# A state-space scan: channels on the partitions, the gate in half tiles ahead of use, the skip term tile by tile on VectorE

## The diff under test

In the scan y now stands with channels on the partitions, two heads to a tile of 128, four tiles in a slot. The operands of the diagonal and the state's products change sides for that, z needs no transposes, and the decay of the state's part comes as rows broadcast by DMA instead of a column per token. The gate is multiplied in parts of 128 channels and 512 tokens, four slots ahead, and kept in a buffer (`sgate`). The gating of a slot and its low part move to the slot behind, ahead of the taps. D is a column per tile: VectorE multiplies and adds it in four instructions of 128 columns (`add_skip`), and GpSimd's product with D goes. The squares can't be summed along the free axis any more: ScalarE squares, GpSimd adds the four tiles and the steps (`square_sum`), and TensorE sums over the partitions at the end (`square_total`). B and C have three buffers, so that the copy of both at each group's end goes.

```diff
+        gate_wh = t("gate_wh", [128, XT, KT, 128], F32R)
+        gate_wl = t("gate_wl", [128, XT, KT, 128], F32R)
+        sgate = t("sgate", [128, XT, TOK])
...
+        dskip = t("dskip", [128, HSTEPS, XT])
+        row_decay = t("row_decay", [128, HC])
...
+        def part_of(p):
+            return p // NCH, (p % NCH) // XT, p % XT
+
+        def part_tokens(p):
+            half = part_of(p)[1]
+            return slice(half * 512, half * 512 + 512)
+
+        def p_part(p):
+            if p < XT:
+                return psum[:, (3, 4, 7, 5)[p], :]
+            if p >= PARTS - XT:
+                return psum[:, p % 2, :]
+            return p_gate
...
+            def load_row_decay(hs, c):
+                for j in range(2):
+                    src = exp_d[c, hs * HH:(hs + 1) * HH, :].rearrange("(a j) l -> j a l", j=2)[j, :, :]
+                    sp.dma_start(by_tile(row_decay[64 * j:64 * j + 64, :]), src.partition_broadcast(64)
+                                 ).then_inc(sem["decay_in"], 16)
...
+            def square_sum(m, c, first_hs):
+                pool.wait_ge(sem["ysq"], m + 1)
+                pool.tensor_tensor(y[:, 0:256], y[:, 0:256], y[:, 256:512], ALU.add).then_inc(sem["sq_half"], 1)
+                pool.wait_ge(sem["sq_half"], m + 1)
+                if first_hs:
+                    pool.tensor_tensor(ssq[:, c, :], y[:, 0:128], y[:, 128:256], ALU.add).then_inc(sem["ssq"], 1)
+                    return
+                pool.tensor_tensor(y[:, 0:128], y[:, 0:128], y[:, 128:256], ALU.add).then_inc(sem["sq_tile"], 1)
+                pool.wait_ge(sem["sq_tile"], m - NCH + 1)
+                pool.tensor_tensor(ssq[:, c, :], ssq[:, c, :], y[:, 0:128], ALU.add).then_inc(sem["ssq"], 1)
...
-                            skip_added(pool, hs - 1 if c == 0 else hs, n - 1, (c - 1) % NCH)
-                        else:
-                            pool.wait_ge(sem["unit_l"], PRE + 1)
-                        pool.tensor_tensor(heads(xskip[:, :]), heads(xtok[:, :]), per_head(dskip[half][:, :]),
-                                           ALU.mult).then_inc(sem["xskip"], 1)
+                            square_sum(n - 1, (c - 1) % NCH, n <= NCH)
...
+            def gate_tanh(p):
+                hs, half, i = part_of(p)
+                act.wait_ge(sem["gate_ready"], p + 1)
+                if p == XT - 1:
+                    act.wait_ge(sem["exp_out"], 16)
+                if hs > 0:
+                    act.wait_ge(sem["z"], NCH * (hs - 1) + XT * (half + 1))
+                act.activation(sgate[:, i, part_tokens(p)], p_part(p), ACT.Tanh, scale=0.5).then_inc(sem["gate_tanh"], 1)
...
             def z_high(m):
-                act.wait_ge(sem["ztr"], m + 1)
-                act.activation(zt_h[:, :, :].rearrange("p a n -> p (a n)"), p_tr, ACT.Copy).then_inc(sem["zh"], 1)
+                act.wait_ge(sem["z"], m + 1)
+                act.activation(zt_h[:, :, :], by_tile(z[:, :]), ACT.Copy).then_inc(sem["zh"], 1)
...
+                            if not (first and half == 0 and c == 1):
+                                act.wait_ge(sem["outp"], n - 1)
+                            z_high(n - 1)
                             square(n - 1)
...
+            def add_skip(src, par, hs, c):
+                for i in range(XT):
+                    ic = slice(i * CHUNK, (i + 1) * CHUNK)
+                    mm = dve.scalar_tensor_tensor(y[:, ic], xch[par][:, i, chunk_cols(c)], dskip[:, hs, i:i + 1],
+                                                  src[:, ic], ALU.mult, ALU.add)
+                return mm
+
             def finish_y(m, c, hs, start):
                 dve.wait_ge(sem["ydiag"], m + 1)
                 if c == 0:
-                    dve.wait_ge(sem["xskip"], m + 1)
                     if not start:
-                        dve.wait_ge(sem["ysq"], m)
-                    dve.tensor_tensor(y[:, :], p_ydiag, xskip[:, :], ALU.add).then_inc(sem["y"], 1)
+                        dve.wait_ge(sem["ssq"], m)
+                    add_skip(p_ydiag, hs % 2, hs, c).then_inc(sem["y"], 1)
                 else:
-                    dve.wait_ge(sem["y_sum"], 7 * hs + c)
+                    dve.wait_ge(sem["y_skip"], 7 * hs + c)
                     dve.tensor_tensor(y[:, :], y[:, :], p_ydiag, ALU.add).then_inc(sem["y"], 1)
+
+            def gated(m, c):
                 dve.wait_ge(sem["y"], m + 1)
-                dve.wait_ge(sem["gate_silu"], m + 1)
-                dve.tensor_tensor(zg[:, :], y[:, :], zg[:, :], ALU.mult).then_inc(sem["z"], 1)
+                dve.wait_ge(sem["gate_silu"], NCH * (m // NCH) + XT * (c // XT + 1))
+                if m > 0:
+                    dve.wait_ge(sem["zl"], m)
+                dve.tensor_tensor(by_tile(z[:, :]), by_tile(y[:, :]), sgate[:, :, chunk_cols(c)], ALU.mult
+                                  ).then_inc(sem["z"], 1)
 
             def z_low(m):
                 dve.wait_ge(sem["zh"], m + 1)
-                dve.tensor_tensor(zt_l[:, :, :].rearrange("p a n -> p (a n)"), p_tr,
-                                  zt_h[:, :, :].rearrange("p a n -> p (a n)").bitcast(F32), ALU.subtract).then_inc(sem["zl"], 1)
+                if m > 0:
+                    dve.wait_ge(sem["outp"], m)
+                dve.tensor_tensor(zt_l[:, :, :], by_tile(z[:, :]), zt_h[:, :, :].bitcast(F32), ALU.subtract
+                                  ).then_inc(sem["zl"], 1)
+
+            def gate_silu(p):
+                i = part_of(p)[2]
+                dve.wait_ge(sem["gate_tanh"], p + 1)
+                dve.scalar_tensor_tensor(sgate[:, i, part_tokens(p)], sgate[:, i, part_tokens(p)], 1.0, p_part(p),
+                                         ALU.add, ALU.mult).then_inc(sem["gate_silu"], 1)
...
+                        if not start:
+                            gated(n - 1, (c - 1) % NCH)
+                            z_low(n - 1)
                         if unit is not None:
                             no = unit_no(g, half, unit)
-                            w, dst = cw[:, unit_tile(g, half, unit), :], unit_dst(half, unit)
+                            w, dst = cw[:, unit_tile(g, half, unit), :], unit_dst(g, half, unit)
                             taps(conv_no(no), w, dst, (1,))
-                        if not start:
-                            if not (first and half == 0 and c == 1):
-                                dve.wait_ge(sem["outp"], n - 1)
-                            z_low(n - 1)
-                        if c == 7 and half == 1 and not last:
-                            dve.wait_ge(sem["yoff"], 7 * hs + 7)
-                            dve.wait_ge(sem["unit_done"], conv_no(unit_no(g, 1, XT)) + 1)
-                            dve.tensor_copy(bc[:, :, :].rearrange("p a n -> p (a n)"),
-                                            bc_next[:, :, :].rearrange("p a n -> p (a n)")).then_inc(sem["bc_copied"], 1)
+                        if start:
+                            gate_silu(2)
                         if unit is not None:
                             taps(conv_no(no), w, dst, (2,))
-                        dve.wait_ge(sem["gate_tanh"], n + 1)
-                        dve.scalar_tensor_tensor(zg[:, :], zg[:, :], 1.0, p_gate, ALU.add, ALU.mult
-                                                 ).then_inc(sem["gate_silu"], 1)
+                        if start:
+                            gate_silu(3)
+                        if n + XT < PARTS:
+                            gate_silu(n + XT)
                         if unit is not None:
                             taps(conv_no(no), w, dst, (3,))
                         if c > 0:
                             dve.wait_ge(sem["yoff"], 7 * hs + c)
-                            dve.wait_ge(sem["ysq"], n)
-                            dve.tensor_tensor(heads(y[:, :]), heads(p_yoff), per_head(tabs[half][:, 1, c, :]),
-                                              ALU.mult).then_inc(sem["yoff_e"], 1)
+                            dve.wait_ge(sem["decay_in"], 32 * (7 * hs + c))
+                            dve.wait_ge(sem["ssq"], n)
+                            dve.tensor_tensor(y[:, :], p_yoff, row_decay[:, :], ALU.mult).then_inc(sem["yoff_e"], 1)
                         if c < NCH - 1:
                             k = 7 * hs + c
                             if c == 0:
...
                                     dve.wait_ge(sem["yoff"], 7 * hs)
                                 dve.tensor_copy(state[:, :], p_state).then_inc(sem["s_new"], 1)
                         if c > 0:
-                            dve.wait_ge(sem["xskip"], n + 1)
                             dve.wait_ge(sem["yoff_e"], 7 * hs + c)
-                            dve.tensor_tensor(y[:, :], y[:, :], xskip[:, :], ALU.add).then_inc(sem["y_sum"], 1)
+                            add_skip(y[:, :], half, hs, c).then_inc(sem["y_skip"], 1)
...
+            def square_total(k):
+                pe.wait_ge(sem["ssq"], SLOTS - NCH + k + 1)
+                if k == 0:
```

(82 more changed lines are left out.)

216 lines of the change are left out of this document (112 added, 104 removed).

## The program it belongs to

```python
proj = hidden_states @ in_proj_w.T                # gate (8192), x, B, C (10240), dt (128)
hBC = silu(conv4(x, B, C));  dt = softplus(dt + dt_bias)
Y_diag = ((C B^T) * exp(segment_sum(A dt))) @ (x * dt)          # in each chunk of 128 tokens
states = B^T @ (x * dt * decay);  Y_off = (C @ carried_state) * exp(cumsum(A dt))
y = Y_diag + Y_off + D * x
y = y * rsqrt(mean(y * y) + eps) * norm_w * silu(gate)
out = y @ out_proj_w.T
```

## Where the time went without the edit

| what | before |
|---|---|
| time, median of 3 runs | 1893.67 us (1892.68 to 1895.07) |
| the profiled execution, its span | 1893.49 us, 1891.8 us |
| TensorE busy | 1831.7 us (97%) |
| VectorE busy | 1420.3 us (75%) |
| GpSimd busy | 1221.3 us (65%) |
| ScalarE busy | 1010.7 us (53%) |
| DMA, largest queue: moved, share of 16 engines | 143.00 MB, 22.9% |
| one ScalarE pass over 128x1024 (first tap) | 1206 ns |
| GpSimd's product with D, 128x512 | 1285 ns x128 |
| mean granted TensorE clock | 0.991 of full speed |

### Its profile

How to read it: one execution, slowest core, us unless ns; L and a number is a source line. 1 busy time by engine, 2 the same in 40 slices (tenths; PEclk the granted TensorE clock), 3 DMA queues, 4 the chain that set the end, 5 groups by cost and what they waited for, 6 DMA issues and landing times. The chain is left out here.

```text
span 1891.8 us, 31348 instructions
## 1 busy us (share of the span) xinstructions
PE 1831.7 (97%) x11604; PEld 1419.5 (75%) x11604; DVE 1420.3 (75%) x1717; ACT 1010.7 (53%) x2231; POOL 1221.3 (65%) x970
## 2 busy tenths in 40 slices
PE   6899999999999999999999999999999999998996
PEld 5677777777777777777777777777777777677885
DVE  6677786777776876778677777687677868795778
ACT  5555555565555555555556555555555555553431
POOL 3776667577676667666757667666766676773433
PEclk9999999999999999999999999999999999999998
DMA  3422212222212221221222221222122122302211
GB/s 106 150 69 79 88 62 88 78 73 84 82 46 87 79 88 67 79 88 62 88 78 73 83 82 46 88 79 87 68 79 87 62 88 68 112 23 62 78 34 45
DMA packets 55367, 145.00 MB, mean 77 GB/s; under 512 B 11696, under 2 KB 17072, under 8 KB 51120
## 3 DMA queue, kind: packets, MB, share of 16 engines
q1 hardware_dynamic: 55216, 143.00, 22.9%
HBM read 137.57 MB, written 5.24 MB: 75 GB/s over the span
## 5 line engine op out<-in xcount | busy, mean ns | idle before, releaser
L747 DVE SCALAR_TENSOR_TENSOR xch<-psum,cw,xch 128x1023 f32<-128x1023 f32 x186 | 237.3, 1276 | 193.3 <-ACT xch L552 193.1
L574 ACT ACTIVATE abc<-abc,tabs 128x128 f32<-128x128 f32 x1024 | 312.8, 388 | 41.4 <-POOL abc L440 40.9
L983 PE MATMUL psum<-xt_h,unit_wh 128*128 128x512 f32 (+1 forms) x664 | 261.3, 394 | 2.7 <-DVE xt_l L274 1.4
L983 PE MATMUL psum<-xt_l,unit_wh 128*128 128x512 f32 (+1 forms) x664 | 259.7, 391 | 0.0
L983 PE MATMUL psum<-xt_h,unit_wl 128*128 128x512 f32 (+1 forms) x664 | 259.4, 391 | 0.0
L490 POOL TENSOR_TENSOR xdec<-xtok,tabs 128x512 f32<-128x512 f32 x112 | 140.1, 1251 | 157.0 <-ACT xtok L579 155.3
L494 POOL TENSOR_TENSOR xdt<-xtok,tabs 128x512 f32<-128x512 f32 x128 | 183.0, 1429 | 72.4 <-ACT xtok L579 72.4
L983 PE MATMUL psum<-gate_wh,xt_h 128*128 128x512 f32 x512 | 227.2, 444 | 0.6 <-ACT gb L582 0.6
L983 PE MATMUL psum<-out_wh,zt_h 128*128 128x512 f32 x512 | 213.2, 416 | 0.0
L983 PE MATMUL psum<-out_wl,zt_h 128*128 128x512 f32 x512 | 202.6, 396 | 0.0
L983 PE MATMUL psum<-gate_wl,xt_h 128*128 128x512 f32 x512 | 202.5, 396 | 0.0
(11 more groups left out here) (174 smaller groups left out, 4142.6 us busy)
## 6 DMA issues: line engine op xcount, KB each, us to landing
abc<-acs_scratch SPq DMA_DIRECT2D x128, 512.0 KB, 3.7
unit_raw<-w_unit SPq DMA_DIRECT2D x79, 256.0 KB, 2.6
raw<-w_out SPq DMA_DIRECT2D x16, 1026.0 KB, 6.4
raw<-w_gate SPq DMA_DIRECT2D x16, 1024.0 KB, 4.8
f_raw<-w_unit SPq DMA_DIRECT2D x20, 256.0 KB, 2.7
down_raw<-w_down SPq DMA_DIRECT2D x11, 256.0 KB, 2.9
acc<-x SPq DMA_DIRECT2D x2, 1024.0 KB, 6.8
tables_scratch<-xch SPq DMA_DIRECT2D x1, 2048.0 KB, 9.5
```

Of the source, the lines that this page charges most:

```text
L574: last = act.activation(abc[c % 2][:, h, :], abc[c % 2][:, h, :], ACT.Exp, bias=tabs[half][:, 0, c, h:h + 1])
L747: dve.scalar_tensor_tensor(dst[:, j:TOK], prod[:, 0:TOK - j], w[:, 3 - j:4 - j], dst[:, j:TOK], ALU.mult, ALU.add).then_inc(sem["tap"], 1)
L983: mm = pe.matmul(dst, a, b, start=(first and i == 0), stop=(last and i == n - 1))
```

## Forecast, written ahead of the run

The prediction took TensorE to bound the kernel where the change acts: its terms made 109 us less, or 1785 us, and 25 us charged for new waits gave 1810 us, with a range of 1770 to 1858 us.

## On the chip

Run time went up by 4.9%.

The changed kernel took 1985.24 us (1984.55 to 1989.89, four runs), the kernel before beside it 1893.18 us: the ratio is 1.0493, with a 95% interval of 1.0472 to 1.0514. It is slower by 92 us.

What follows compares the result with a forecast made beforehand.

Steps and rivals of the forecast that it cites:

- the charge for the loop: Scan slots: the loop between mask products comes close to the shortened slot, so 25 us of new waits on TensorE.
- the sums ahead of the mask: Slots without a unit: squares, summed by GpSimd in three steps, now stand before the next mask; no size given.
- The way to a slower end that the prediction named: Scan: the loop outgrows the old slot by 0.3 us in each of 128 slots, about 1932 us; chance of slower 0.12.
- the transposes' union and the interruption: TensorE: four transposes of z per slot go, 76.8 us; one gate interruption fewer per slot, perhaps another 5 us.
- The diagonal products: TensorE: 16 become 8 per slot, only loads of weights halve; a fifth of 148.0 us saved, 30 us.
- The state's output in four pieces: TensorE: one product of 512 columns (1.02 us) becomes four of 128 (1.05 us together), 3 us more.

## Afterwards

### Why the prediction was wrong

The prediction was 1810 us, with a range of 1770 to 1858; the kernel took 1985.24 us. It had TensorE's list shrink by 109 us and charged 25 us for new waits. TensorE's list did shrink, by some 55 us, so that alone would have given about 1838 us; the waits cost some 147 us and not 25 (both are estimates from the starts below).

**The main cause: the gate product was put behind the next slot's mask product (VectorE's product of the masked exponentials with C B^T), so that the slot's hand-overs stand in a row ahead of the work that the next slot needs.** Before, VectorE gated y at the end of its own slot, and had other work while ScalarE and TensorE took z on. In the changed kernel VectorE gates after the mask product; then ScalarE rounds z (0.63 us) and squares (0.62 us), VectorE stands for the rounding, for ScalarE's next pass and for the free buffer of y, and GpSimd's list stands for the squares, which it sums ahead of the mask that the exponentials need. VectorE's three waits came to 0.76, 0.32 and 0.81 us in the slot that was looked at, GpSimd's wait for the squares to 183.4 of 1200 us. With the gate product back at the end of its slot, and the low part of z behind the first tap where a slot has taps, the kernel took 1917.33 us: 68 of the 92 us came back, although VectorE's busy time was no shorter (1641 against 1629 us). The low part is not what gave that: moved later alone, behind the first tap or, without taps, behind the gate's second pass, it made the kernel 75 us slower. The gate product moved alone was not run. How the 68 us part between VectorE's and GpSimd's waits was not settled: with GpSimd's three additions kept in place but waiting for nothing the kernel took 1955.32 us, 30 us less, but that also frees y earlier.

**The step that failed is the charge for the loop.** The prediction did see that the gate product, the rounding and the low part would stand between the mask product and the taps, and that the sums would stand before the mask. It put the loop at 9.5 + 2.3 = 11.8 us, compared that with the mean slot, 12.5 us less what TensorE saves, and charged 25 us. But the loop that it summed goes through three taps, and by the starts of the mask products it is the three slots in eight without taps that got longer: 11.4, 11.4 and about 8.4 us before, 12.7, 12.7 and 10.4 us after, and 15.5 us more in the last step, which has no taps at all; slots with taps together took no longer. For those slots the prediction named the sums ahead of the mask and gave no figure. There the gate product, ScalarE's rounding and square, GpSimd's sums and the pieces of the skip term made the 12.7 us. The mean slot hid those three. The way to a slower end that the prediction named, the loop outgrowing the slot, was near the right one; it gave it 0.3 us a slot, and it was 92 / 128 = 0.72 us on the mean.

**The skip term had no price in it.** VectorE multiplies and adds it in four pieces now. Cut in four, with both tensors in SBUF, it took 2.28 us of VectorE per slot, where the one addition before took 1.02 us, since a piece can wait for a whole GpSimd instruction (1.39 us where an undisturbed piece took 0.34). With one tensor in PSUM a piece fell from 630 to 343 ns, VectorE was busy 135.5 us less, but the time fell by only 30 us, and by only 8 us once the gate product was back in its slot. It was no reason to leave the product with GpSimd: there the kernel took 2033.02 us, since GpSimd's list was on the way.

**GpSimd's sums of squares were the third part.** With the gate product back and the skip term's source in PSUM the kernel still took 1909.68 us; without the sums in 15 of 16 steps, their work and the wait for them, 1875.70 us. They replaced a sum that ScalarE had done as it squared.

**Two terms of TensorE were mis-sized.** They were taken from unions of busy time, and a matmul's duration overlaps the next one's start. What counts is from start to start of successive groups. TensorE in one slot of the kernel before in which it never stood:

```profile
909.03 1.15 PE L1153 MATMUL psum<-xdt,abc 128*64 128x64 f32 x32
910.11 0.66 PE L1018 MATMUL psum<-ident,xch 128*128 128x128 f32 x4
...
919.17 0.40 PE L983 MATMUL psum<-gate_wh,xt_h 128*128 128x512 f32 x1
...
922.38 1.02 PE L1121 MATMUL psum<-state,bc 128*128 128x512 f32 x2
923.24 1.02 PE L1145 MATMUL psum<-xdec,gb 128*128 128x512 f32 x2
924.19 1.15 PE L1153 MATMUL psum<-xdt,abc 128*64 128x64 f32 x32
```

and the same groups in such a slot of the changed kernel:

```profile
987.45 1.09 PE L1256 MATMUL psum<-abc,xdt 128*64 128x128 f32 x16
988.47 0.66 PE L1107 MATMUL psum<-ident,xch 128*128 128x128 f32 x4
...
997.55 0.40 PE L1071 MATMUL psum<-xt_h,gate_wh 128*128 128x512 f32 x1
...
1000.35 1.05 PE L1218 MATMUL psum<-c_ch,state 128*128 128x128 f32 x8
1001.23 1.02 PE L1246 MATMUL psum<-xdec,gb 128*128 128x512 f32 x2
1002.19 1.09 PE L1256 MATMUL psum<-abc,xdt 128*64 128x128 f32 x16
```

Gate and transposes went from 922.38 - 919.17 = 3.21 us to 1000.35 - 997.55 = 2.80 us: 0.41 us, 52 us in 128 slots, where the transposes' union and the interruption had been put at 82 us. The diagonal products went from 1.08 to 1.02 us, 8 us in all, not 30: half the loads of weights gave almost nothing. The state's output in four pieces went from 0.86 to 0.88 us, near the 3 us in all that were predicted. (In slots without a unit, where the gate follows it, the gate's second product starts 1.09 to 1.22 us behind it before and 1.13 to 1.25 us after; the gate's first start is no good measure there, as it lay 0.46 to 0.88 us behind the same group before.) The whole slot with a unit went from 924.19 - 909.03 = 15.16 us to 1002.19 - 987.45 = 14.74 us, by 0.42 us. So TensorE's list shrank by some 55 us in 128 slots, about half of what was forecast, to a limit of about 1838 us (an estimate from these starts). TensorE's whole busy time, in which overlaps count once, agrees roughly: 1831.7 us before, 1789.5 us in the kernel at 1875.70 us, in which TensorE still stands at times. The Trainium skill, "Perfetto Trace Analysis", section "Identifying the Most-Contended Engine", says that the busy share of matmuls is no good measure of how close TensorE is to its limit, as pipelined ones look smaller in the trace. That they are pipelined shows here, starts 0.23 us apart where one lasts 0.39 us; but by its own duration one looks longer here than it costs, not smaller.

In sum, with the parts taken off in this order: 1985.24, less 68 for the places of the gate product and the low part, less 8 for the skip term, less 34 for the sums, is 1875.70 us, 17 us below the kernel before. TensorE's shorter list would allow some 38 us more; the waits that still hold them were not taken apart. In another order the parts have other sizes, since they hide each other.

### What to carry to other kernels

When work is moved into the next slot, lay the new chain of hand-overs beside each kind of slot, those with the least work above all, and not beside the mean one: here the mean slot seemed to have room, and the slots without taps had none. Place a result that other engines must pass on at the end of a list, with own work behind it, and not directly ahead of the first thing that needs it back. Price a product on TensorE by the length of a whole slot in which TensorE never stands, or from start to start over several groups. Before calling an engine the limit, take busy time off it: 135 us less of VectorE were worth 30 us here, 163 us less of it 10 us in one run, and 119 us less of it with 211 us more of GpSimd cost 48.

### What the runs showed of the hardware

A VectorE instruction with two tensors in SBUF waited for GpSimd's instruction, and the wait counts as its own busy time. Four pieces of 128 columns took 4.00 us beside a full GpSimd, three of them 1.39, 1.37 and 1.13 us beside GpSimd instructions of 1.35, 1.35 and 1.09 us; the 203 pieces of that kernel with no GpSimd instruction beside them took 0.34 to 0.35 us, and with one of the tensors in PSUM none of 512 took over 0.35 us. So what is cut in four may wait several times: the same 512 columns took 0.77 us on the mean as one instruction. GpSimd waits too: its product of x with dt took 2.03 us while VectorE's mask product and gate product ran beside it (from 969.04), and 1.04 us the next time (from 980.47). The Trainium skill, "SBUF — State Buffer", section "Who interferes with whom", says that a VectorE instruction with two SBUF inputs contends with a GpSimd instruction that reads SBUF, that the pair of ports that they share is an exclusive lock, and that the order of issue decides who blocks. The traces agree with the first, and with either engine waiting for the other, by the numbers above; no run here tested the order.
